# Convolution after attention: the scale moves into the splits, soft plus is spread over later groups, and only side taps are laid out in memory

## The chip, the cores and the metric

The kernel runs on one core of one Trainium2 chip. The metric is the device time of one execution, in microseconds, of which the median of several runs is taken.

## What is computed

The input x has 256 x 256 pixels of 128 channels in f32. The reference, cut to what matters here:

```python
# layer 0: gated row attention on a group norm of x
z  = layer_norm(gn(x)) * gamma + beta
q, k, v, g = z @ Wq, z @ Wk, z @ Wv, z @ Wg           # 4 heads of 32
attn = softmax(q k^T / sqrt(32) + (z @ Wb)^T + mask)  # along each image row
x = x + (sigmoid(g) * (attn @ v)) @ Wout
# layer 1: two circular 7x7 convolutions per channel, then a scan of 8 equal steps
y = gn(x)
gate_B = sigmoid(conv(y, gate_B_kernel));  b = conv(y, B_kernel) * gate_B
h = (1 - 0.5**8) * (softplus(b) + 1e-6)   # what the scan comes to in the kernel, up to the border pixels
x = x + h @ W_out + b_out
```

Pixels whose first gate differs from one half (a 7 x 7 patch round the corner of the image) are computed apart, in a small stage.

## The kernel before, in words

Six stages run one after the other, each with a block of programs for the engines and a barrier behind it: `first_stage` (statistics and weights), `norm_stage`, `attention_stage`, `corner_stage`, `conv_stage` and `output_stage`.

**Norm** goes over 128 steps of two image rows. TensorE transposes and centres, ScalarE squares and takes the reciprocal deviation, VectorE applies scale and gain, GpSimd adds beta. SyncE issues, by L366 `step`, a load of x every fourth step, one store of z (L356) a step and four small stores of the bias (L363) every fourth. The function `rows` (L328) writes the first 24 steps and the last 22 out with constants and puts 96 in a hardware loop of eight steps.

**Attention** goes over 256 image rows in the same manner (`rows`, L584: 8 written out, 240 in a loop of four rows, the rest written out). VectorE, ScalarE and TensorE share the work of a row; VectorE's L825 adds the residual from the tile `at_x`, which SyncE loads (L609), and its result is stored by SyncE twice (L615, L616). Each row's `step` on SyncE also calls `tables(i)` (L619): one DMA (L622) copies the flat kernels of one channel's high or low part from DRAM to DRAM, shifted once for each of 16 columns (`tapx`), and one (L624) does the like for the side taps (`sidex`). A row has 9 DMA issues on SyncE.

**Convolution.** Pixels are spread so that a partition is one of 8 x 16 positions in a block. Channels come in four chunks of 32, each with four strips, so there are 16 steps. For each step SyncE loads five pieces `cv_raw0..4` (L1184), GpSimd subtracts the mean (L1275) and multiplies by the scale (L1277), ScalarE copies each piece to f16 (`cv_xc` high, L1351), and VectorE takes the rest (low, L1354). The side columns and corners go from tile to tile by DMA (L1198, L1211, L1220). TensorE multiplies, for each channel, with taps in `cv_tk` (L1300) and side taps in `cv_ts` (L1309). Eight groups of four channels use four banks `cv_cp` in turn. TensorE first does the inside parts of groups 0 to 3, then their edges, then groups 4 to 7 one by one. For each group ScalarE takes the sigmoid (the gate, L1363) and VectorE the hidden product (L1417), which frees the bank. After groups 3 and 7, that is for each half of 16 channels, VectorE takes the magnitude (L1426), ScalarE loads a table and takes Exp and Ln (L1372, L1374), VectorE adds (soft plus, L1432), and ScalarE issues the store (L1378). High and low splits of the next step's five pieces stand ahead of gate 0 and of hidden product 0. At the start of a chunk SyncE loads the taps of eight channels at a time (`kernels`, L1223): eight DMAs of 133 KB (L1231), each to 16 partitions, and one of side taps (L1234), as soon as the last chunk has used that tile.

The order by hand on VectorE:

```python
for g in range(GPS):
    if more:
        for j in SPLIT_BEFORE.get(g, ()):
            split(dve, m, k, j, "low")
    hidden(m, k, g)
    if g % EGS == EGS - 1:
        magnitude(m, k, g // EGS)
        softplus(m, k, g // EGS)
```

Of the kernel before, what the change touches and what calls it, by code (L numbers as in the profile page):

```python
# [284 lines left out]
def norm_stage(nc, d, b):  # L285
# [11 lines left out]
    with ExitStack() as ctx:  # L297
# [26 lines left out]
        eps_ready, log_ready = sem("no_eps"), sem("no_log")  # L324
# [24 lines left out]
        def _(sp):  # L349
# [15 lines left out]

            def step(i, u, m):  # L366
# [5 lines left out]
                if within(i, u, 13) and (u - 13) % GROUP == GROUP - 1:  # L372
                    store_bias(i - 13, u - 13, m)

            rows(sp, step)
            for s in range(RING):
                sp.wait_ge(stored[s], NS // RING * 16)
            for s in range(2):
                sp.wait_ge(bias_out[s], NS // GROUP // 2 * (GROUP * 16))
# [137 lines left out]
def attention_stage(nc, d, b):  # L517
# [17 lines left out]
    with ExitStack() as ctx:  # L535
# [43 lines left out]
        tables_out = sem("at_tables")  # L579
# [23 lines left out]
        def _(sp):  # L603
# [15 lines left out]
            def tables(i):  # L619

                line, part = 2 * PITCH, SIDE * SPAN * SROW
                sp.dma_start(d["tapx"][:, :, ds(i, 1), :].rearrange("m t o k -> m t (o k)"),  # L622
                             bass.AP(d["flat"].tensor, i * FLAT, [[1, BW], [line, TAPS], [1, line]])).then_inc(tables_out, 16)
                sp.dma_start(d["sidex"][:, ds(i, 1), :].rearrange("(a j) o k -> a j (o k)", j=SIDE),  # L624
                             bass.AP(d["side"].tensor, i * part, [[SROW, BH + 2 * R], [SPAN * SROW, SIDE], [1, BH * SROW]]))\
                    .then_inc(tables_out, 16)

# [8 lines left out]
            def step(i, u):  # L636
# [7 lines left out]
                if before(i, N):  # L644
                    tables(i)

            rows(sp, step)
            sp.wait_ge(tables_out, N * 2 * 16)
# [461 lines left out]
def conv_stage(nc, d, b):  # L1110
# [19 lines left out]
    SIDES_P = ROWS_IN * SIDE  # L1130
    OWN = R * SIDE
# [3 lines left out]
    with ExitStack() as ctx:  # L1135
# [6 lines left out]
        raw = [sb(f"cv_raw{j}", [P, XP, WB, CCH]) for j in range(PIECES)]  # L1142
# [5 lines left out]
        tk = [sb(f"cv_tk{g}", [P, WROWS, TG, 2, 2, PITCH], F16) for g in range(TGS)]  # L1148
        h = [sb(f"cv_h{s}", [P, SUB, P]) for s in range(2)]
# [7 lines left out]
        stored = [sem(f"cv_stored{s}") for s in range(2)]  # L1157
        centred, scaled, high_ready, low_ready, zeroed = (sem(f"cv_{x}") for x in ("cen", "sca", "hi", "lo", "zero"))
# [3 lines left out]
        by_dve = sem("cv_bydve")  # L1162
# [9 lines left out]
        SPLIT_BEFORE = {0: tuple(range(PIECES))}  # L1172
# [3 lines left out]
        def _(sp):  # L1176
            sp.sem_inc(low_ready, PIECES)

            def load(q, s, j):

                hold(sp, low_ready, q * (STRIPS * PIECES) + (s * PIECES + j + 1), sp_passed)
                v = d["x1h"][ds(q + s // STRIPS, 1), (s % STRIPS * SROWS + j * XP) * BH:(s % STRIPS * SROWS + (j + 1) * XP) * BH].squeeze(0)
                v = v.rearrange("(a h) m b c -> h m a (b c)", h=BH).rearrange("h m a x -> (h m) a x")
                sp.dma_start(raw[j][:, :, :, :].rearrange("p a b c -> p a (b c)"), v).then_inc(raw_in[j], 16)  # L1184
# [6 lines left out]
            def sides(q, s):  # L1191
                k = s % 2
                hold(sp, low_ready, q * (STRIPS * PIECES) + ((s + 2) * PIECES), sp_passed)
# [29 lines left out]
            def kernels(q, g):  # L1223
# [3 lines left out]
                block = TG * 2 * 2 * PITCH  # L1227
# [39 lines left out]
        def _(pool):  # L1267
            def strip(q, m, pieces):
                mean, scale = (b[name][:, ds(q * CCH, CCH)].unsqueeze(1).to_broadcast([P, XP * WB, CCH])
                               for name in ("mean0", "xscale"))  # L1270
                for j in range(PIECES):
# [13 lines left out]
            for m in range(1, STRIPS):  # L1285
                strip(0, m, range(PIECES))
# [417 lines left out]
```

## Time and profile before

| what | us |
|---|---|
| median of 3 runs | 3703.39 (3702.59 to 3703.76) |
| the profiled execution: its own time | 3695.9 |
| its span | 3694.1 |
| norm, from the start of the stage to its last bias store | 116 to 465 |
| attention | 484 to 2456 |
| corner | 2456 to 2501 |
| convolution | 2501 to 3255 |
| output | 3259 to 3694 |

Over the span TensorE is busy 78%, VectorE 64%, ScalarE 61% and GpSimd 46%. Such shares are averages over stages with different limits; each stage has to be read by itself. In the profile's rows PE is TensorE, DVE VectorE, ACT ScalarE, POOL GpSimd and SP SyncE; a "q" behind an engine's name is its sequencer, which waits, branches and issues DMAs and does not count as busy. Tile names carry no buffer number.

### The profile page before, as it was taken

What the parts mean: (1) busy time and instruction counts of PE and PEld (TensorE: products, weight loads), DVE (VectorE), ACT (ScalarE), POOL (GpSimd) and SP (SyncE); (2) the same over time, 40 slices, a digit from 0 to 9 for tenths busy, and PEclk for the clock granted to TensorE, in tenths of its full rate; (3) what the DMA queues carried; (4) which work ended last, traced back from release to release, by engine and by line L of the source; (5) the groups of instructions that cost most, each with busy time, mean ns of one, the idle gap of its engine ahead of it and who ended that gap; (6) DMA issues with size and microseconds to landing.
All of it is one profiled execution on the core that took longest, in us unless ns stands there. A gap on an engine that the chain in (4) does not pass through costs nothing. (4 is left out here: it accounts for less than half of the span.)

```text
span 3694.1 us, 93331 instructions
## 1 busy us (share of the span) xinstructions
PE 2870.5 (78%) x25364; PEld 2186.3 (59%) x25364; DVE 2371.9 (64%) x6899; ACT 2240.4 (61%) x6015; POOL 1716.9 (46%) x1718
## 2 busy tenths in 40 slices
PE   0799979999999999999999999952768776735465
PEld 0344356666666666666666666642767776734454
DVE  8655557777777777777777777776667575612222
ACT  0577767777777777777777777751545554522122
POOL 0355624444444444444444444436858685413344
PEclk9999989999999999999999999985888888868899
DMA  9465423333333333333333333336574747466654
GB/s 392 153 204 197 170 67 71 71 70 71 71 71 71 70 71 71 71 71 71 71 71 71 71 71 71 71 73 138 181 188 161 196 147 190 129 245 248 251 189 184
DMA packets 635631, 473.29 MB, mean 128 GB/s; under 512 B 369233, under 2 KB 549950, under 8 KB 621566
## 3 DMA queue, kind: packets, MB, share of 16 engines
q1 hardware_dynamic: 627198, 369.57, 37.9%
q10 hardware_dynamic: 8352, 102.76, 7.1%
q8 instruction: 36, 0.59, 0.1%
q14 instruction: 45, 0.37, 0.0%
HBM read 275.17 MB, written 178.17 MB: 123 GB/s over the span
## 5 line engine op out<-in xcount | busy, mean ns | idle before, releaser
L876 ACT ACTIVATE at_p<-at_p,at_top 128x256 f32<-128x256 f32 x2048 | 1022.1, 500 | 446.3 <-DVE at_top L789 442.3
L789 DVE CUSTOM_DVE_ANT_0 at_p<-at_s,nbias 128x256 f32<-128x256 f32 x2048 | 763.6, 420 | 285.6 <-issue 147.5
L919 POOL TENSOR_TENSOR at_rb<-at_rec,half 128x256 f32<-128x256 f32 x256 | 157.6, 616 | 1106.6 <-DVE at_rec L804 1106.6
L709 PE MATMUL at_ptp<-ident,at_p 128*128 128x128 f32 x4096 | 576.6, 275 | 68.2 <-DVE at_pt L798 63.8
L1300 PE MATMUL cv_cp<-cv_tk,cv_xc 128*128 128x96 f16 (+1 forms) x4608 | 450.9, 255 | 165.1 <-DVE cv_h L1417 69.5
L709 PEld LDWEIGHTS at_ptp<-ident,at_p 128*128 128x128 f32 x4096 | 467.8, 141 | 143.7 <-ACT at_p L876 105.1
L1300 PEld LDWEIGHTS cv_cp<-cv_tk,cv_xc 128*128 128x128 f16 x4608 | 419.8, 155 | 179.0 <-issue 91.9
L876 ACT ACTIVATION_READ_ACCUMULATOR at_p<-at_p,at_top 128x1 f32 x2048 | 385.0, 188 | 0.0
L694 PE MATMUL at_s<-at_qk 32*128 32x256 f32 x4096 | 293.7, 399 | 85.2 <-ACT at_gate L868 83.4
L798 DVE COPY at_pt<-at_ptp 128x512 f32<-128x512 f32 x512 | 349.0, 682 | 1.0 <-PE at_ptp L709 1.0
L1275 POOL TENSOR_TENSOR cv_raw<-cv_raw,mean 128x1024 f32<-128x1024 f32 x78 | 241.5, 3096 | 215.3 <-DMA cv_raw<-x_halo 213.5
L1610 DVE TENSOR_TENSOR ou_res<-ou_res,ou_op 128x512 f32<-128x512 f32 x128 | 88.0, 687 | 341.4 <-POOL ou_res L1546 303.6
L884 ACT ACTIVATE at_pt<-at_ptp 128x512 f32<-128x512 f32 x512 | 295.5, 577 | 2.0 <-PE at_ptp L709 2.0
L1590 ACT ACTIVATE ou_ht<-ou_tp,ou_eps 128x512 f32<-128x512 f32 x128 | 88.0, 688 | 335.9 <-PE ou_tp L1569 335.9
L1546 POOL TENSOR_TENSOR ou_res<-ou_res,bout 128x512 f32<-128x512 f32 x128 | 165.0, 1290 | 259.2 <-DMA ou_res<-x_rows 259.1
L722 PE MATMUL at_or<-at_pt,at_v 128*32 128x256 f32 x4096 | 274.1, 385 | 1.8 <-ACT at_pt L884 1.3
L508 POOL TENSOR_SCALAR no_z<-no_z,beta 128x512 f32<-128x512 f32 x128 | 199.4, 1564 | 163.3 <-DVE no_z L485 163.3
L694 PEld LDWEIGHTS at_s<-at_qk 32*128 32x128 f32 x4096 | 198.0, 184 | 126.6 <-issue 126.2
L1559 PE MATMUL ou_op<-w,ou_ht 128*128 128x128 f32 x1024 | 151.2, 293 | 142.1 <-DVE ou_res L1610 122.4
L1277 POOL TENSOR_TENSOR cv_raw<-cv_raw,xscale 128x1024 f32<-128x1024 f32 x78 | 253.7, 3252 | 15.0 <-POOL cv_raw L1275 14.6
L1559 PEld LDWEIGHTS ou_op<-w,ou_ht 128*128 128x128 f32 x1024 | 131.1, 200 | 161.7 <-ACT ou_ht L1590 114.0
L1432 DVE SCALAR_TENSOR_TENSOR cv_h<-cv_h,cv_soft 128x2048 f32<-128x2048 f32 x32 | 108.3, 3383 | 171.3 <-ACT cv_soft L1374 171.3
(164 smaller groups left out, 5605.1 us busy)
## 6 DMA issues: line engine op xcount, KB each, us to landing
cv_raw<-x_halo SPq DMA_DIRECT2D x80, 512.0 KB, 6.9
st_x<-in_x_dram ACTq DMA_DIRECT2D x8, 4096.0 KB, 18.6
zn_transposed<-no_z SPq DMA_DIRECT2D x128, 256.0 KB, 2.1
at_znt<-zn_transposed SPq DMA_DIRECT2D x256, 128.0 KB, 2.2
at_x<-in_x_dram SPq DMA_DIRECT2D x512, 64.0 KB
x_rows<-at_x SPq DMA_DIRECT2D x512, 64.0 KB
x_halo<-at_x SPq DMA_DIRECT2D x512, 64.0 KB
hidden<-cv_h ACTq DMA_DIRECT2D x32, 1024.0 KB, 4.8
```

The lines of the kernel that those rows point to most:

```text
L508: pool.tensor_scalar(zt[u % RING][:, :], zt[u % RING][:, :], b["beta"][:, 0:1], None, ALU.add).then_inc(z_ready, 1)
L694: last = nc.tensor.matmul(s_ps[h][:, j, :], qk[u % RING][lo:lo + DH, 0, j * P:(j + 1) * P], qk[u % RING][lo:lo + DH, 1, :], start=True, st ...
L709: last = nc.tensor.transpose(pt_ps[h % 2][:, k, j * P:(j + 1) * P], probs[s][:, h, j, k * P:(k + 1) * P], b["ident"][:, :])
L722: last = nc.tensor.matmul(or_ps[lo:lo + DH, 0, :], v[u % RING][:, k, lo:lo + DH], pt[u % 2][h][:, k, :], start=(k == 0), stop=(k == WT - 1 ...
L789: last = dve.tensor_tensor_reduce(out=probs[u % 2][:, h, j, :], in0=s_ps[h][:, j, :], in1=b["nbias"][:, j, h, :], scale=1.0, scalar=3.0e38 ...
L798: dve.tensor_copy(pt[u % 2][h][:, :, :], pt_ps[h % 2][:, :, :]).then_inc(pt_odd, 1)
L876: last = act.activation(row, row, ACT.Exp, scale=-1.0, bias=top[u % 2][:, j, h:h + 1], accum_out=tot[u % 2][:, j, h:h + 1])
L884: act.activation(pt[u % 2][h][:, :, :], pt_ps[h % 2][:, :, :], ACT.Copy).then_inc(pt_even, 1)
L1275: pool.tensor_tensor(flat, flat, mean, ALU.subtract).then_inc(centred, 1)
L1277: pool.tensor_tensor(flat, flat, scale, ALU.mult).then_inc(scaled, 1)
L1300: last = nc.tensor.matmul(out[:, orow:orow + nr], blocks, tk[cl // TG][:, mr:mr + nr, cl % TG, part, :, 0:BW], start=last is None and cl % ...
L1559: last = nc.tensor.matmul(op[i % 2][:, (QW - 1 - j) * C:(QW - j) * C], ht[i % 2][:, j * P:(j + 1) * P], b["w2"][:, :], start=True, stop=True)
```

## The change

- `tables` leaves attention. The copy of taps by column (`tapx`) is gone altogether. The side taps are laid out by a new `side_taps` in norm, two DMAs a step.
- `cv_tk` has its axes in another order, and each tap DMA reads the flat kernels directly: 256 pieces of 532 bytes instead of 112 pieces of 1216 bytes.
- The five `cv_raw` tiles become one. GpSimd only subtracts the mean. The splits run per group of four channels and per half of the rows (six and four rows): ScalarE multiplies by that group's scale while it converts, VectorE multiplies again and subtracts, in 16 instructions each where there were five.
- Magnitude, Exp with Ln, and soft plus of a half move behind later groups, on both engines. The convolution programs of both engines are written out without loops.
- In the prologue VectorE no longer normalises two of the pieces, and zeroes two tap tiles ahead of the first split.

The core of the diff:

```diff
@@ norm_stage, sync
+            def side_taps(i):
+                part = SIDE * SPAN * SROW
+                for k in range(RP):
+                    sp.dma_start(d["sidex"][:, ds(i * RP + k, 1), :].rearrange("(a j) o k -> a j (o k)", j=SIDE),
+                                 bass.AP(d["side"].tensor, i * (RP * part) + k * part,
+                                         [[SROW, BH + 2 * R], [SPAN * SROW, SIDE], [1, BH * SROW]])).then_inc(sides_out, 16)
...
+                if within(i, u, 0):
+                    side_taps(i)
@@ attention_stage, sync
-                if before(i, N):
-                    tables(i)
@@ conv_stage
-        raw = [sb(f"cv_raw{j}", [P, XP, WB, CCH]) for j in range(PIECES)]
+        raw = sb("cv_raw", [P, XR, WB, CCH])
...
-        tk = [sb(f"cv_tk{g}", [P, WROWS, TG, 2, 2, PITCH], F16) for g in range(TGS)]
+        tk = [sb(f"cv_tk{g}", [P, TG, 2, WROWS, 2, PITCH], F16) for g in range(TGS)]
...
-                hold(sp, low_ready, q * (STRIPS * PIECES) + (s * PIECES + j + 1), sp_passed)
+                hold(sp, low_ready, q * (STRIPS * HS) + (s * HS + (0 if j < HALVES[0][1] else 1) + 1), sp_passed)
...
-                    taps = bass.AP(d["tapx"].tensor, q * (TGS * block) + g * block,
-                                   [[TAPS * 2 * C * 2 * PITCH, BW], [2 * C * 2 * PITCH, TAPS], [1, block]])
-                    sp.dma_start(tk[g][hm * BW:(hm + 1) * BW, BH - 1 - hm:BH - 1 - hm + TAPS]
-                                 .rearrange("p r c h k u -> p r (c h k u)"), taps).then_inc(tk_in[g], 16)
+                    taps = bass.AP(d["flat"].tensor, q * (CCH * 2 * FLAT) + g * TG * 2 * FLAT,
+                                   [[1, BW], [FLAT, TG * 2], [1, TAPROWS]])
+                    sp.dma_start(tk[g][hm * BW:(hm + 1) * BW, :, :, BH - 1 - hm:BH - 1 - hm + TAPS]
+                                 .rearrange("p c h r k u -> p (c h) (r k u)"), taps).then_inc(tk_in[g], 16)
@@ conv_stage, gpsimd
                         pool.tensor_tensor(flat, flat, mean, ALU.subtract).then_inc(centred, 1)
-                        hold(pool, centred, q * (STRIPS * PIECES) + (m * PIECES + (j + 1)), pool_passed)
-                        pool.tensor_tensor(flat, flat, scale, ALU.mult).then_inc(scaled, 1)
@@ conv_stage, the splits
-                eng.activation(x[:, 0], of, ACT.Copy).then_inc(high_ready, 1)
-                eng.tensor_tensor(x[:, 1], of, x[:, 0], ALU.subtract).then_inc(low_ready, 1)
+                        act.activation(x[:, 0], of, ACT.Identity, scale=scale).then_inc(high_ready, 1)
+                        last = dve.scalar_tensor_tensor(x[:, 1], of, scale, x[:, 0], ALU.mult, ALU.subtract)
@@ conv_stage, scalar
+            split_high(0)
+            for n in range(STEPS):
+                if n + 1 < STEPS:
+                    split_high(n + 1)
+                if n > 0:
+                    logarithm(n * SUBS - 1)
+                for g in range(GPS):
+                    gate(n, g)
+                    if g == 1 and n > 0:
+                        store(n * SUBS - 1)
+                    if g == 5:
+                        logarithm(n * SUBS)
+                store(n * SUBS)
@@ conv_stage, vector
+            for g in range(2):
+                zeros(g)
+            split_low(0)
+            for g in range(2, TGS):
+                zeros(g)
+            for n in range(STEPS):
+                if n + 1 < STEPS:
+                    split_low(n + 1)
+                for g in range(GPS):
+                    hidden(n, g)
+                    if g == 0 and n > 0:
+                        softplus(n * SUBS - 1)
+                    if g == 3:
+                        magnitude(n * SUBS)
+                    if g == 5:
+                        softplus(n * SUBS)
+                magnitude(n * SUBS + 1)
```

Here `SUBS` is 2: `n * SUBS` is the first half of step n's channels, `n * SUBS - 1` the second half of the step before.

## Rows read from the trace of the kernel before

**Rows 1.** SyncE's own waits, 484:2456 us (attention): releaser, us in total, times, longest.

```profile
SPq L86 <- PE at_s L680: 26.0, 9, 6.3
```

**Rows 2.** The engines' waits in the same stretch, those ahead of L825.

```profile
DVE at_x L825 <- DMA at_x<-in_x_dram: 86.0, 164, 1.8
...
DVE at_x L825 <- issue: 68.2, 61, 1.3
```

**Rows 3.** Windows: two stretches of attention, then three convolution steps.

```profile
core 0: us, PE busy (x) PEld busy (x) DVE busy (x) ACT busy (x) POOL busy (x), PEclk, DMA share, GB/s
515.49:543.20 27.71, 25.98 (x260) 20.80 (x256) 22.44 (x95) 23.45 (x80) 13.37 (x20) 1.00 0.37 81
1000.00:1031.10 31.10, 28.03 (x258) 20.48 (x258) 23.23 (x95) 23.81 (x80) 13.34 (x21) 1.00 0.32 71
2704.67:2757.83 53.16, 33.26 (x384) 31.71 (x385) 33.31 (x21) 27.09 (x24) 31.48 (x10) 0.79 0.87 194
2757.83:2805.30 47.47, 33.99 (x385) 33.02 (x385) 28.96 (x14) 19.11 (x19) 37.70 (x13) 0.79 0.67 198
2841.85:2881.34 39.49, 30.89 (x385) 30.40 (x385) 28.23 (x18) 22.91 (x21) 31.69 (x10) 0.89 0.50 160
```

**Rows 4.** SyncE's own waits, 166.2:419.4 us (norm's loop).

```profile
SPq L86 <- POOL no_z L508: 79.9, 72, 1.9
SPq L86 <- PE no_zp L393: 45.9, 24, 2.0
```

**Rows 5.** SyncE in order of time, norm: start, us, engine, line, tiles.

```profile
260.20 0.35 SPq L352 DMA_DIRECT2D next_x<-in_x_dram  x1
...
270.75 0.35 SPq L352 DMA_DIRECT2D next_x<-in_x_dram  x1
```

**Rows 6.** TensorE in order of time, starts on group 4 (idle before in brackets).

```profile
2580.75 1.33 PE L1300 MATMUL cv_cp<-cv_tk,cv_xc 128*128 128x256 f16 x9 [4.90 <-DMA cv_ts<-side_taps_by_pixel]
...
2757.83 1.34 PE L1300 MATMUL cv_cp<-cv_tk,cv_xc 128*128 128x256 f16 x9 [8.04 <-DMA cv_ts<-side_taps_by_pixel]
...
2805.30 1.33 PE L1300 MATMUL cv_cp<-cv_tk,cv_xc 128*128 128x256 f16 x9 [6.78 <-DVE cv_h L1417]
...
2881.34 1.34 PE L1300 MATMUL cv_cp<-cv_tk,cv_xc 128*128 128x256 f16 x9 [8.60 <-DVE cv_h L1417]
...
3196.72 1.34 PE L1300 MATMUL cv_cp<-cv_tk,cv_xc 128*128 128x256 f16 x9 [4.79 <-DVE cv_h L1417]
```

**Rows 7.** Instructions of the convolution's lines: count, duration ns min/median/max.

```profile
L1351 ACT ACTIVATE cv_xc<-cv_raw x80: 1038/1052/1073, 2513.9 to 3191.7; 128x1024 f16<-128x1024 f32 x80
L1363 ACT ACTIVATE cv_h<-cv_cp,kscale x128: 673/691/708, 2578.4 to 3243.4; 128x512 f32<-128x512 f32 x128
L1372 ACT ACTIVATE cv_soft<-cv_soft x32: 1909/1947/1970, 2585.6 to 3248.6; 128x2048 f32<-128x2048 f32 x32
L1426 DVE SCALAR_TENSOR_TENSOR cv_soft<-cv_h x32: 2291/3343/4436, 2581.9 to 3244.9; 128x2048 f32<-128x2048 f32 x32
L1432 DVE SCALAR_TENSOR_TENSOR cv_h<-cv_h,cv_soft x32: 2291/3998/4087, 2589.5 to 3252.4; 128x2048 f32<-128x2048 f32 x32
```

**Rows 8.** ScalarE and VectorE in order of time, end of a step.

```profile
2863.47 1.28 ACT L1371 ACT_TABLE_LOAD   x1 [4.77 <-DVE cv_soft L1426]
...
2872.73 7.89 DVE L1354 TENSOR_TENSOR cv_xc<-cv_raw,cv_xc 128x1024 f16<-128x1024 f32 x5
```

**Rows 9.** SyncE in order of time, one attention row.

```profile
2380.86 0.69 SPq L622 DMA_DIRECT2D taps_by_column<-flat_kernels  x1
2381.82 0.90 SPq L624 DMA_DIRECT2D side_taps_by_pixel<-side_taps  x1
2383.11 0.37 SPq L605 DMA_DIRECT2D at_znt<-zn_transposed  x1
```

**Rows 10.** The page's costliest groups, GpSimd's two operations: busy, mean ns.

```profile
L1275 POOL TENSOR_TENSOR cv_raw<-cv_raw,mean 128x1024 f32<-128x1024 f32 x78 | 241.5, 3096 | 215.3 <-DMA cv_raw<-x_halo 213.5
L1277 POOL TENSOR_TENSOR cv_raw<-cv_raw,xscale 128x1024 f32<-128x1024 f32 x78 | 253.7, 3252 | 15.0 <-POOL cv_raw L1275 14.6
```

More of the change, by code:

```diff
@@ L1367, in logarithm, with split_high @@
-            def logarithm(m, k, v):
-                n = m * (2 * SUBS) + (k * SUBS + v)
-                hold(act, mag_ready, n + 1, act_passed)
+            def split_high(n):
+                if n >= 2:
+                    act.wait_ge(group_done, (n - 1) * GPS + GPS)
+                for half in range(HS):
+                    act.wait_ge(centred, n * PIECES + HALVES[half][1])
+                    for gg in range(GPS):
+                        x, of, scale = parts(n, half, gg)
+                        act.activation(x[:, 0], of, ACT.Identity, scale=scale).then_inc(high_ready, 1)
@@ L1371, in logarithm, with gate @@
+            def gate(n, g):
+                i = n * SUBS + g // EGS
+                if g % EGS == 0 and i >= HR:
+                    act.wait_ge(stored[i % HR], i // HR * 16)
+                act.wait_ge(group_done, (n + 1) * GPS + g + 1)
+                act.activation(bank(n, g), cp[g % EGS][:, :, :, 0, :], ACT.Sigmoid, scale=b["kscale"][:, 0:1])\
+                    .then_inc(gate_done, 1)
+            def logarithm(i):
+                hold(act, mag_ready, i + 1, act_passed)
                 act.preload_act_table_set("natural_log_exp_and_others")
@@ L1400, in _, with store @@
-            for s in range(2):
-                act.sem_inc(stored[s], 16)
-            for j in range(PIECES):
-                split(act, 0, -1, j, "high")
-            steps(0, False)
-            with act.Fori(1, STEPS // 2 - 1) as m:
-                steps(m, False)
-            steps(STEPS // 2 - 1, True)
-            for s in range(2):
-                act.wait_ge(stored[s], STEPS * 16 + 16)
+            def store(i):
+                act.wait_ge(h_ready, i + 1)
+                v = i % SUBS
+                act.dma_start(d["h"][i // SUBS, :, v * SUB:(v + 1) * SUB, :], h[i % HR][:, :, :]).then_inc(stored[i % HR], 16)
@@ L1411, in _ @@
+            store(STEPS * SUBS - 1)
+            for r in range(HR):
+                act.wait_ge(stored[r], (STEPS * SUBS + HR - 1 - r) // HR * 16)
         @block.vector
         def _(dve):
[L1413 to L1418 removed]
@@ L1420, in magnitude, with split_low @@
[L1420 to L1426 removed]
+            def split_low(n):
+                for half in range(HS):
+                    for gg in range(GPS):
+                        x, of, scale = parts(n, half, gg)
+                        dve.wait_ge(high_ready, (n * HS + half) * GPS + gg + 1)
+                        last = dve.scalar_tensor_tensor(x[:, 1], of, scale, x[:, 0], ALU.mult, ALU.subtract)
+                    last.then_inc(low_ready, 1)
@@ L1475, in output_stage @@
+            softplus(STEPS * SUBS - 1)
 def output_stage(nc, d, b):
```

166 lines of the change are left out of this document (42 added, 124 removed).

## The prediction

> **What bounds the kernel now.** I read the windows by stage, the DMA queue's own waits, the engines' waits, then the order of time inside one convolution step. The change touches three stages, each with its own bound.
>
> *Attention (484 to 2456 us).* SyncE is the bound. It waits 26.0 us for its main releaser in 1972 us [rows 1]; the rest of the time it issues. The rows agree: VectorE stands 86.0 + 68.2 us ahead of the residual addition L825, whose inputs and buffers come and go by SyncE's DMAs [rows 2]. The strongest sign is the same work at two paces. The windows 515.49:543.20 and 1000:1031.10 hold four image rows each (80 ScalarE and 95 VectorE operations in both). The first lies in the rows written out with constants, where SyncE has less to compute, and takes 27.71 us, 6.93 a row; the second in the loop takes 31.10 us, 7.77 a row [rows 3].
>
> *Norm (116 to 465 us).* SyncE has room: over the 96 steps in the loop it waits 79.9 + 45.9 = 125.8 us of 253.2 [rows 4], so it works 127.4/96 = 1.33 us a step. The stage takes 10.55 us for four steps (260.20 to 270.75), 2.64 a step [rows 5].
>
> *Convolution (2500 to 3255 us).* A chain round VectorE and ScalarE. A clean step lasts 39.49 us, in which TensorE is busy 30.89 [rows 3]; TensorE then stands 8.60 us for a bank that VectorE has to empty [rows 6]. Ahead of that stand, one after the other, magnitude (3.34), table load (1.28), Exp and Ln (1.95 each), soft plus (4.00), five low splits (7.89), table, gate and hidden product [rows 7, 8]. Where a chunk of channels changes, the step takes 53.16 us with the DMA engines 0.87 busy [rows 3].
>
> **The change, part by part.**
>
> *Attention: both table DMAs leave SyncE.* From the first table issue at 2380.86 to the next load's at 2383.11 is 2.25 us [rows 9]: 0.96 to the side-tap issue, 1.29 from there to the load, of which about 0.1 is the load's own registers. That leaves 7.77 - 2.15 = 5.6 us of SyncE work a row, under 6.93. What is late next is what paces the constant rows: TensorE, busy 25.98 of 27.71 [rows 3]. The loop's window less the wait at L825 bounds it from above: 154.2 us over the 225 waits is 0.69 each, so four of them taken from 31.10 leave 28.36, 7.09 a row. Between 6.93 and 7.09 I take 7.0. 240 rows run in the loop and the first few still live on SyncE's lead; I count 236: 236 x 0.77 = **-182 us** (bounds -160 and -198).
>
> *Norm: two side-tap DMAs a step enter SyncE's queue*, 256 in all. One costs 1.29 - 0.1 = 1.18 us with its registers [rows 9]. Queued behind them are the z stores (VectorE waits for these eight steps later), the loads of x and the bias stores. SyncE then needs 1.33 + 2 x 1.18 = 3.69 us a step against 2.64 and becomes the bound: 96 x 1.05 = +101. The 24 leading steps have constants, about 0.91 an issue: 1.82 + 0.5 = 2.3 a step, close to the old pace, +5 for a start already late. At the end no side taps are left while everything else has caught up: -10. Sum **+96 us**. Bounds: an issue of 1.05 gives +70; one of 1.3 gives +120. The edit is not free in any case, since the cover was 1.31 us a step and it asks 2.36.
>
> *Convolution, VectorE and ScalarE.* GpSimd's multiplications (78 x 3.25 us) go, and at 3.10 each five subtractions [rows 10] take 15.5 us a step or less instead of 31, and data is centred long before its split. The high split becomes 16 ScalarE operations, eight of 384 and eight of 256 elements. From the 1052 ns at 1024 and 1947 at 2048 elements [rows 7] an element is 0.874 ns and the rest 157. With about 90 ns more for a scale by pointer (the gate's 691 ns at 512 elements against 605 on that line) and some 90 ns hidden back to back (gates follow each other at about 0.6 us), an operation takes 0.49 and 0.38: 8 x 0.87 = 7.0 to 7.3 us, where it was 5. The low split is 16 short operations, about 6.8 us, behind the high ones. What it gains is the order: soft plus and magnitude stand between the hidden products of other groups. Counting from T, TensorE's start on group 4: it has half its 30.9 us of work in groups 4 to 7, so gate 7 ends at T + 15.4 + 0.7, about 16.4 with the wait; high split to 23.7; table, Exp, Ln 5.2 to 28.9 (the low split ends at about 26.5 beside it); table 1.28 and gate 0.69 to 30.9; hidden 0 to T+31.7. TensorE alone needs 30.9. Waits that are new: the store behind gate 1 waits for soft plus, with gates 2 and 3 queued behind it, but hidden 2 is then done at about T+4 and group 6 starts at T+7.7; and a load of the first piece now waits for three pieces' low split, about 3 us, covered by the 15 us that centred data would lie ready. A GpSimd operation in VectorE's way costs soft plus up to 1.7 us (2.29 to 4.09 [rows 7]). I take 32.5, bounds 31 and 36.
>
> On one price a page speaks against this. The Trainium skill, "ScalarE: Activation LUTs", section "What ACT_TABLE_LOAD costs", has 186 ns plus 0.833 ns an element and 93 ns for each pointer operand. It would make the pair 0.60 + 0.49 us, the split 8.7 us and the sum about 20 us later over fifteen steps; the clean 1052 ns for 1024 elements agrees with its first two figures.
>
> *Convolution, chunk changes.* The tap tiles are now read from the flat kernels: 256 pieces of 532 B a DMA where it was 112 of 1216 B, the same bytes and the same eight issues. I cost it at nothing, since all of it goes to 16 partitions of the tile as before; below nothing is possible too (smaller pieces, but without the copy's 64 rows), from -5 to +25 us a chunk. The DMA engines did 0.87 x 53.16 = 46 us in that step and 0.67 x 47.47 = 32 in the next [rows 3]; the two steps can't shrink below these 78 us, so I take 82 us for the pair, 100.6 before, instead of 65. TensorE's waits for taps (8.04 us at group 4 [rows 6]) thus stay.
>
> From T of step 0 to that of step 7 it was 2881.34 - 2580.75 = 300.6 us [rows 6]: new, 36 + 2 x 32.5 and then 82 + 2 x 32.5 = 248, -52. From step 7 to 14 it was 315.4 [rows 6]: new 147 + 82 + 32.5 = 261.5, -54. Last step -1. The prologue has three fewer waits on GpSimd's scaling and zeroes two tap tiles first, so the second tap load is issued some 12 us earlier: -12. Sum **-120 us** (bounds -75 and -160).
>
> *Total.* -182 + 96 - 120 = -206. The profiled execution took 3695.9 us (span 3694.1), 7.5 below the median 3703.4; carried over, 3695.9 - 206 = 3490 there and 3703.4 - 206 = **3497 us** as a median.
>
> **The rivals.**
>
> *A, tap loads double.* Each 532 B piece costs like one of 1216 B, so a chunk's taps take twice the engine time at a place where the engines are already 0.87 busy [rows 3]. For it: the pieces start on 2 B boundaries and the tiles are filled 16 partitions at a time. Against it: bytes don't grow. The taps' share is the difference of the two steps, 46.2 - 0.50 x 39.49 = 26.5 us a chunk [rows 3], and twice that over four chunks adds 106: 3603.
>
> *B, attention has another floor.* With SyncE gone the loop rows settle at 7.45, since waits are worked out in registers there. For it: TensorE's busy time in the loop window is 28.03 against 25.98 [rows 3]. Against it: the durations of the single operations are equal. 236 x 0.32 = -76 instead of -182, 106 later: 3603 as well.
>
> *C, side taps are hidden in norm.* If their issue runs faster than in attention (under 0.65 us), the stage stays at 2.64: 3401. Against it, no other issue of so many short pieces in the trace is that short.
>
> *D, slower than before.* The splits read and write runs of four channels, and every engine pays for each run. A step has 8 x (96 + 64) = 1280 runs on ScalarE, all in the chain. All 206 us are lost at 13 us a step, 10 ns a run; at 12 ns it gives 3703 + 40 = 3745. For it: no operation in the trace reads SBUF in runs of four. Against it: the gate reads runs of 16 at no more than the pointer's price [rows 7]. By the Trainium skill, "SBUF — State Buffer", section "Door 1: The DMA port swizzle", a stride is free while each 16-byte line is used twice or more, which four f32 or four f16 fulfil; the sum goes without this.
>
> **How the numbers follow.** Forecast 0.72, A 0.09, B 0.10, C 0.05, D 0.04. The forecast's own range is 3430 (-198 + 85 - 160 = -273, attention and convolution at their far bounds and norm in part) to 3560 (-163 + 120 - 100 = -143). With room for a part of A and B, so that no more than two in ten is left out, it becomes 3430 to 3590; C, D and full A or B lie outside. A difference within 0.2% (7 us) is about what a measurement of this kernel can't tell from none: 0.02 falls there, 0.94 below, 0.04 above, from D.
>
> **What the next profile would show.** SyncE's waits in norm near zero, the stage at 3.7 us a step; in attention SyncE waiting over 1 us a row, no idle time at L825, four rows in 28.0; in the convolution steps of 32 to 33 us with ScalarE's table loads in the chain, TensorE's waits for tap tiles at chunk changes unchanged, GpSimd about 190 us busy. Wrong would be: SyncE still waiting in norm (C), loop rows over 7.2 (B), split operations above 0.6 us (D), tap waits over 15 us (A).

## The result and the profile after

| what | before | after |
|---|---|---|
| median (four runs each, same chip) | 3703.57 (3702.59 to 3705.8) | 3599.64 (3593.78 to 3600.82) |
| the profiled execution: its own time, its span | 3695.9, 3694.1 | 3599.79, 3597.8 |
| attention, first to last residual addition | 1950.1 | 1745.9 |
| start of attention (first residual addition) | 508.55 | 619.24 |
| convolution, hidden product 0 of step 0 to that of step 15 | 648.4 | 659.2 |

The ratio is 0.9715, with a 95% interval of 0.9699 to 0.9732. The kernel is faster by 104 us; 206 were forecast, and the result lies 10 us above the range. Attention gave 204 us, norm took 111, and the convolution, from which I expected 120, gave some 3: counted at hidden product 0 of a step, as in the table, its prologue ends 15 us earlier relative to attention and its steps take 11 us more; counted at TensorE's start on group 4, as in [rows 6], the prologue ends 6 us earlier and steps 0 to 14 take 4 us more.

**Attention and norm.** SyncE's own waits in the changed kernel, the two largest of VectorE in the attention stretch (which answer to [rows 1, 2]), two windows of four image rows (the first holds the same four rows, written out with constants, as the first of [rows 3]; the second lies in the loop), and SyncE in order of time in norm's loop.

```profile
SPq L86 <- PE at_s L678: 358.2, 250, 8.1
...
DVE at_p L787 <- issue: 146.4, 134, 1.2
DVE at_p L787 <- PE at_s L692: 128.8, 122, 3.0
```

```profile
626.16:653.87 27.71, 25.99 (x260) 20.80 (x256) 22.45 (x93) 23.45 (x80) 13.36 (x20) 1.00 0.34 78
1000.00:1027.50 27.50, 26.23 (x258) 20.77 (x257) 22.55 (x93) 23.43 (x81) 13.33 (x21) 1.00 0.33 76
```

```profile
308.84 0.36 SPq L352 DMA_DIRECT2D next_x<-in_x_dram  x1
...
323.77 0.37 SPq L352 DMA_DIRECT2D next_x<-in_x_dram  x1
...
330.57 2.09 SPq L370 DMA_DIRECT2D side_taps_by_pixel<-side_taps  x2
333.02 0.39 SPq L356 DMA_DIRECT2D zn_transposed<-no_z  x1
333.70 2.03 SPq L370 DMA_DIRECT2D side_taps_by_pixel<-side_taps  x2
...
339.17 0.36 SPq L352 DMA_DIRECT2D next_x<-in_x_dram  x1
```

SyncE waits for TensorE in 250 of the 256 rows, 1.4 us each; the residual addition (now L823) has no idle time before it but 0.8 us, once. A loop row takes 27.50/4 = 6.88 us, where it took 7.77. The rows written out with constants at the start of the stage take 27.71 us for four, exactly as before [rows 3]: SyncE had not held them, with both table DMAs in its queue. In norm SyncE no longer waits at all in the loop, against [rows 4]; the two side-tap issues fill the time between its other DMAs, and four steps take 14.93 and 15.40 us, where it was 10.55 [rows 5].

**Convolution.** Windows of the changed kernel: the two steps at the first change of chunk, then the two clean steps behind them (the columns are those of [rows 3]); TensorE's starts with idle time at that change; and the operations of the convolution's lines (count, ns min/median/max), which answer to [rows 7, 10].

```profile
2602.14:2657.54 55.40, 33.87 (x384) 32.15 (x385) 29.54 (x33) 26.58 (x34) 8.26 (x4) 0.78 0.93 168
2657.54:2702.96 45.42, 34.91 (x384) 33.73 (x385) 22.54 (x24) 24.39 (x30) 20.18 (x7) 0.80 0.80 218
2702.96:2743.17 40.21, 32.26 (x388) 31.14 (x385) 30.05 (x29) 25.52 (x32) 11.60 (x6) 0.86 0.47 154
2743.17:2778.78 35.61, 30.73 (x385) 30.27 (x385) 25.07 (x29) 25.39 (x32) 15.93 (x6) 0.90 0.57 159
```

```profile
2602.14 1.35 PE L1284 MATMUL cv_cp<-cv_tk,cv_xc 128*128 128x256 f16 x9 [5.46 <-DVE cv_h L1400]
2636.94 7.86 PE L1284 MATMUL cv_cp<-cv_tk,cv_xc 128*128 128x256 f16 x72 [12.07 <-DMA cv_ts<-side_taps_by_pixel]
...
2657.54 1.34 PE L1284 MATMUL cv_cp<-cv_tk,cv_xc 128*128 128x256 f16 x9 [8.03 <-DMA cv_ts<-side_taps_by_pixel]
...
2668.82 0.95 PE L1284 MATMUL cv_cp<-cv_tk,cv_xc 128*128 128x256 f16 x9 [1.86 <-DMA cv_ts<-side_taps_by_pixel]
```

```profile
L1345 ACT ACTIVATE cv_xc<-cv_raw,xscale x256: 484/562/668, 2419.4 to 3092.4; 128x384 f16<-128x384 f32 x64, 128x256 f16<-128x256 f32 x64
L1394 DVE SCALAR_TENSOR_TENSOR cv_xc<-cv_raw,xscale,cv_xc x256: 467/494/2789, 2426.1 to 3095.6; 128x384 f16<-128x384 f32 x64, 128x256 f16<-128x256 f32 x64
L1414 DVE SCALAR_TENSOR_TENSOR cv_h<-cv_h,cv_soft x32: 2279/2294/10984, 2496.1 to 3155.7; 128x2048 f32<-128x2048 f32 x32
L1272 POOL TENSOR_TENSOR cv_raw<-cv_raw,mean x80: 2334/2414/7135, 2412.4 to 3066.0; 128x1024 f32<-128x1024 f32 x80
```

The pair of steps at the change lasts 55.40 + 45.42 = 100.8 us. It lasted 100.6 before [rows 3]: nothing of the shorter work on VectorE, ScalarE and GpSimd shows in it. TensorE stands 12.07 + 8.03 + 1.86 us for tap tiles. The clean steps are 40.21 and 35.61 us, where I had 32.5.

**Two new waits in the steps.** ScalarE in order of time in the clean step that starts at 2743.17; after it the place where soft plus is slow, in the step before: VectorE, ScalarE, GpSimd.

```profile
2746.44 0.33 ACTq L1367 DMA_DIRECT2D hidden<-cv_h  x1
2746.81 1.27 ACT L1353 ACTIVATE cv_h<-cv_cp,kscale 128x512 f32<-128x512 f32 x2 [3.91 <-DVE cv_h L1414]
2754.01 1.28 ACT L1353 ACTIVATE cv_h<-cv_cp,kscale 128x512 f32<-128x512 f32 x2 [5.93 <-DMA hidden<-cv_h]
...
2763.32 7.41 ACT L1345 ACTIVATE cv_xc<-cv_raw,xscale 128x384 f16<-128x384 f32 x16 [0.20 <-issue]
```

```profile
2702.12 10.95 DVE L1414 SCALAR_TENSOR_TENSOR cv_h<-cv_h,cv_soft 128x2048 f32<-128x2048 f32 x1
...
2713.47 1.27 ACT L1353 ACTIVATE cv_h<-cv_cp,kscale 128x512 f32<-128x512 f32 x2 [11.48 <-DVE cv_h L1414]
...
2699.16 11.76 POOL L1272 TENSOR_TENSOR cv_raw<-cv_raw,mean 128x1024 f32<-128x1024 f32 x5 [12.69 <-DMA cv_raw<-x_halo]
```

First: the store of a half is issued only after its soft plus, which now stands behind hidden product 0 (2746.44). With two hidden tiles gate 4 writes the tile that this store reads, so it waits for the landing, 5.93 us, and starts at T + 10.84, where T = 2743.17 is the start of group 4 as in the prediction. Behind it in ScalarE's order stand gate 5, the table loads, Exp and Ln of the first half (6.5 us together) and gates 6 and 7, and only then the split, at T + 20.15. Second: at 2702.12 soft plus takes 10.95 us, in step with the end of GpSimd's five subtractions (2699.16 + 11.76 = 2710.92), and the store behind gate 1, with gates 2 and 3 behind it, stands 11.48 us. Four of the 32 soft plus are like this, one in each chunk (10.9 to 11.0 us each), and the step behind each of them is one of the four long clean steps (40.0 to 41.1 us; the other three take 35.6 to 36.2).

### The profile page after: what moved, and what is told of

The parts are those of the page before. It is cut to its first block and busy times, and to the rows that moved or that the text cites. A ratio compares the mean times of both kernels' runs of the same rounds, so it can differ in the third digit from the quotient of the medians.

```text
span 3597.8 us, 91799 instructions
## 1 busy us (share of the span) xinstructions
PE 2806.8 (78%) x25364; PEld 2221.5 (62%) x25364; DVE 2296.3 (64%) x7071; ACT 2264.4 (63%) x6191; POOL 1448.6 (40%) x1642
## 5 line engine op out<-in xcount | busy, mean ns | idle before, releaser
L787 DVE CUSTOM_DVE_ANT_0 at_p<-at_s,nbias 128x256 f32<-128x256 f32 x2048 | 754.3, 415 | 276.0 <-issue 147.2
L707 PE MATMUL at_ptp<-ident,at_p 128*128 128x128 f32 x4096 | 533.5, 273 | 1.8 <-ACT at_pt L882 1.3
L1272 POOL TENSOR_TENSOR cv_raw<-cv_raw,mean 128x1024 f32<-128x1024 f32 x80 | 223.1, 2817 | 476.7 <-DMA cv_raw<-x_halo 476.7
L487 DVE TENSOR_SCALAR no_y<-no_zp,gn_col 128x512 f32<-128x512 f32 x128 | 103.4, 809 | 245.4 <-PE no_yc L414 156.3
L1400 DVE SCALAR_TENSOR_TENSOR cv_h<-cv_cp,kscale,cv_h 128x512 f32<-128x512 f32 x128 | 92.6, 747 | 210.7 <-ACT cv_h L1353 210.7
```

Of the source, the lines that this page charges most:

```text
L707: last = nc.tensor.transpose(pt_ps[h % 2][:, k, j * P:(j + 1) * P], probs[s][:, h, j, k * P:(k + 1) * P], b["ident"][:, :])
L787: last = dve.tensor_tensor_reduce(out=probs[u % 2][:, h, j, :], in0=s_ps[h][:, j, :], in1=b["nbias"][:, j, h, :], scale=1.0, scalar=3.0e38 ...
L1272: pool.tensor_tensor(flat, flat, mean, ALU.subtract).then_inc(centred, 1)
```

## The experiments

The theory after the first reading: the convolution's gain was lost to three things of the change, the store behind the late soft plus, GpSimd's unbroken run, and the tap tiles' transfers. The rivals: one of them alone, the spread of soft plus as such, or a floor that was there before. Times are of one run each beside the 3599.64 of the changed kernel (whose own runs spread over 7 us; the kernel before, run again beside the experiments, took 3694.95 to 3710.01), the last run in three rounds. The steps tell more. For every run they are the same reading: the time from one start of TensorE on group 4 to the next, as in [rows 6]. "First" is step 0 to 1, "clean" the mean of seven steps away from a change of chunk, "pair" the mean of the three pairs at one.

| run | us | first | clean | pair | step 0 to 14 |
|---|---|---|---|---|---|
| before | 3703.57 | 47.4 | 37.9 | 101.1 | 616.0 |
| predicted | 3497 | 36 | 32.5 | 82 | 509.5 |
| after | 3599.64 | 44.8 | 38.6 | 101.7 | 619.7 |
| e4_side_attn | 3494.69 | 45.3 | 38.6 | 102.7 | 623.6 |
| e6_gap | 3582.89 | 44.5 | 35.8 | 101.8 | 600.3 |
| e6b_unrolled | 3600.6 | 44.4 | 38.5 | 101.1 | 617.4 |
| e8_old_order | 3601.41 | 45.4 | 37.8 | 103.6 | 621.0 |
| e5b_hr3 | 3567.31 | 44.5 | 36.5 | 97.5 | 592.3 |
| e5a_one_ts | 3571.82 | 43.3 | 37.5 | 96.5 | 594.9 |
| e5c_hr3_gap | 3545.0 | 42.4 | 33.6 | 97.5 | 569.9 |
| e11_tapx | 3579.26 | 41.5 | 38.4 | 95.2 | 596.1 |
| e10_tiny_taps | 3502.62 | 44.2 | 35.7 | 76.5 | 523.5 |
| b10_tiny_before | 3650.9 | 48.8 | 37.9 | 85.0 | 569.4 |
| e10c_all | 3481.06 | 42.5 | 33.7 | 75.5 | 505.1 |
| e12_best | 3457.18 | 44.2 | 34.7 | 99.5 | 585.6 |

**Side taps in attention instead of norm.** The norm loop loses its two DMAs a step, an attention row gets one.

```diff
-                if within(i, u, 0):
-                    side_taps(i)
...
+                if before(i, N):
+                    side_taps(i)
```

> The changed kernel with the side taps laid out in attention again, one DMA a row, and none in norm. If SyncE's issue is what costs norm its 110 us, norm returns to 2.64 us a step. If SyncE bound attention before and one table DMA (1.18 us) on top of 5.6 us a row still fits under 6.9 us, attention stays at 6.9 us a row; the whole is then near 3600 - 110 = 3490 us. Rival: the attention rows gain only with both table DMAs gone (the loops of the other engines or the DMA engines were the matter); then rows go back to 7.3 or more and the whole stays near 3600.

Measured: 3494.69 us, 105 less. Four attention rows, and SyncE's own waits in attention from 500 us to 2200 us:

```profile
1000.00:1027.50 27.50, 26.23 (x259) 20.78 (x257) 22.55 (x93) 23.44 (x81) 13.35 (x21) 1.00 0.34 79
```

```profile
SPq L86 <- PE at_s L686: 39.8, 63, 5.5
```

From the first to the last residual addition it is 1745.9 us, as in the changed kernel. SyncE's reserve was just enough: its waits fell from 342.9 us (in a stretch of the same 1700 us of the changed kernel's attention) to 39.8, so one issue fits and two, as before the change, didn't. The norm term was therefore avoidable, nearly in full.

**A pause between GpSimd's subtractions.** The loops are written out, and each subtraction waits for the semaphore of the one before it, which orders nothing new.

```diff
+                    if n + j > 0:
+                        pool.wait_ge(centred, n * PIECES + j)
                     pool.tensor_tensor(flat, flat, mean, ALU.subtract).then_inc(centred, 1)
```

> The changed kernel, but GpSimd waits before each subtraction for the semaphore of its own one before, as it did between subtraction and multiplication in the kernel before, and its program is written out. Theory P (port): soft plus stands up to 10.95 us because GpSimd's five subtractions follow without a break and VectorE can't get in between; with the break soft plus takes at most 4.1 us, the third steps fall from 41 to about 36 us and three further ones by 2 to 4 us: -25 to -40 us. Theory S (store): the steps are held by gate 4 waiting for the store of the second half; then soft plus gets shorter but steps by less than 2 us each, -10 us at most in all.

Measured: 3582.89 us. VectorE's soft plus and GpSimd at the place shown above:

```profile
2697.68 4.05 DVE L1416 SCALAR_TENSOR_TENSOR cv_h<-cv_h,cv_soft 128x2048 f32<-128x2048 f32 x1
...
2694.71 16.25 POOL L1274 TENSOR_TENSOR cv_raw<-cv_raw,mean 128x1024 f32<-128x1024 f32 x5 [11.84 <-DMA cv_raw<-x_halo]
```

GpSimd's five take longer (16.25 instead of 11.76 us) and soft plus 4.05 instead of 10.95. The step of 40.2 us becomes 35.8, and so do the three others that were long; the short clean steps and the pairs don't move. The gain of 17 us is thus less than the 25 to 40 I expected. The control has the same written-out loop without the wait:

> Control for the run in which GpSimd waits for its own previous subtraction: the changed kernel with GpSimd's loop written out in the same way, but without that wait. If the pause between its subtractions brought the 17 us, this one stays at 3597 to 3602 us, and the soft plus behind hidden product 0 still takes up to 11 us. If the written-out loop brought them, 3580 to 3586 us.

Measured: 3600.6 us. So the pause brings it, not the loop's form.

**The old order of soft plus, with the new splits.** Magnitude, table load, Exp, Ln and soft plus go back behind groups 3 and 7.

```diff
                 for g in range(GPS):
                     hidden(n, g)
-                    if g == 0 and n > 0:
-                        softplus(n * SUBS - 1)
-                    if g == 3:
-                        magnitude(n * SUBS)
-                    if g == 5:
-                        softplus(n * SUBS)
-                magnitude(n * SUBS + 1)
+                    if g % EGS == EGS - 1:
+                        magnitude(n * SUBS + g // EGS)
+                        softplus(n * SUBS + g // EGS)
```

> The changed kernel with magnitude, Exp, Ln and soft plus put back right behind groups 3 and 7 on both engines, and the stores where they were; splits, taps and norm stay as changed. If the spread of soft plus is worth what was forecast for it, clean steps become about 39 us and the convolution 40 to 60 us longer (3650). If the spread brings nothing, because the store and the port take back what it gives, the whole stays within 15 us of 3600. If it harms at chunk changes, it is shorter than 3600.

Measured: 3601.41 us, clean steps 37.8 against 38.6, pairs 103.6 against 101.7. As it stands in the change, the spread brings nothing measurable: what it takes out of the chain, its two waits put back.

**Three hidden tiles, and its control.** The third tile needs room, so one tile of side taps is filled once: both runs leave out the side taps of later channels and 15 transfers of 252 KB. The first has three hidden tiles, the control two.

```diff
-    HR = 2
+    HR = 3
...
-        ts = [sb(f"cv_ts{g}", [SIDES_P, TG, 2, BH * 2, 2, R], F16) for g in range(TGS)]
+        ts = [sb("cv_ts0", [SIDES_P, TG, 2, BH * 2, 2, R], F16)] * TGS
```

> The changed kernel with three hidden tiles in turn instead of two. To have the room, one tile of side taps serves all channels and is filled once (the side taps of later channels are left out, and with them 15 transfers of 252 KB). Theory S: gate 4's waits for the store (93 us in all) vanish, clean steps fall from 35.6 to about 33 us, and the step behind a chunk change (52 us) by 8 to 10: -60 to -80 us in all. Theory P: the waits vanish but the time goes to soft plus's own waits: -20 us or less. The missing transfers alone are worth about 3 us of the DMA engines a chunk, up to -12 us.

> Control for the run with three hidden tiles: the changed kernel with one tile of side taps filled once and still two hidden tiles (leaves out the side taps of later channels, 15 transfers of 252 KB). If the third tile brought the 32 us of that run, this one lies within 8 us of the changed kernel, 3592 to 3600 us, with steps of 40 and 36 us away from the chunk change. If it was the transfers, it lies near 3567 us and only the steps at the chunk change are shorter.

Measured: 3567.31 and 3571.82 us. My reading of the first run, that the third tile brought 32 us, was wrong: 28 came from the transfers left out (in the steps, 16 at the three pairs, 8 at clean steps, two of which missed the slow soft plus, and 1 at the first step), and 4 from the tile. ScalarE's waits in the convolution, first the control, then the run with three tiles:

```profile
ACT cv_h L1354 <- DMA hidden<-cv_h: 98.7, 15, 11.0
ACT cv_h L1354 <- DVE cv_h L1415: 69.3, 15, 11.6
```

```profile
ACT cv_h L1354 <- PE cv_cp L1292: 104.6, 37, 9.3
ACT cv_h L1354 <- DVE cv_h L1415: 74.3, 15, 11.7
```

The 98.7 us of waits for the store vanish and waits for TensorE take their place, so nearly nothing is gained while GpSimd's run and the pairs still hold the steps: where a clean step is not held by soft plus it goes from 36 to 33.5 us, but the pairs give back a microsecond each on average (96.5, then 97.5), and in the step behind the first change of chunk the slow soft plus appears (41.0 us) where the control had missed it (36.2).

**Both.** The same with GpSimd's pause.

> The changed kernel with three hidden tiles, one tile of side taps filled once (leaves out the side taps of later channels and their 15 transfers), and GpSimd waiting for its own previous subtraction. Alone these gave -32 and -17 us. If the two waits (a gate for the store's landing, the store for a soft plus that stands behind GpSimd's unbroken run) are two causes, the gains add: about 3551 us. If the second is only a cause of the first, the third tile has already hidden it: about 3565 us. Steps away from the chunk change 33 to 35 us, at the change still 49 + 41 or more, since the taps are untouched.

Measured: 3545.0 us, all seven clean steps 32.1 to 34.0; the gains add, as they would for two separate causes (3551 expected). With both waits gone the clean step is within 1.1 us of the 32.5 I had computed; the pair still lasts 97.5.

**The bytes of the taps.** From the second chunk on a tap transfer brings one channel of eight, with every issue and wait kept.

```diff
+                few = TG if isinstance(q, int) and q == 0 else 1
                 for hm in range(BH):
...
-                                   [[1, BW], [FLAT, TG * 2], [1, TAPROWS]])
+                                   [[1, BW], [FLAT, few * 2], [1, TAPROWS]])
```

> The changed kernel, but from the second chunk on each tap transfer brings one channel of eight instead of eight (it leaves out the taps of the other channels, so the result of chunks 1 to 3 is not the reference's; every transfer, wait and matmul is still issued). It prices the bytes of the taps at the three chunk changes. If the tap transfers' time sets the pair of steps there (52.1 + 40.9 us in the changed kernel, and 48.0 ahead of it), the pair falls to the 82 us of my prediction, three times some 12 to 18 us: 3545 to 3565 us in all, and TensorE's waits for taps go. The rival, that the steps at the change are set by ScalarE's and VectorE's queues (gates behind the store, soft plus behind the gates), expects the pair to stay within 5 us of what it is: 3585 to 3600 us.

Measured: 3502.62 us, 97 less, twice what I expected. The windows of the pair, TensorE's starts with idle time in it, and what is left of its waits for taps in the whole convolution:

```profile
2597.01:2635.46 38.45, 32.70 (x384) 31.65 (x385) 24.90 (x29) 25.36 (x32) 10.26 (x4) 0.86 0.56 169
2635.46:2674.82 39.36, 32.87 (x384) 32.30 (x385) 23.05 (x29) 25.38 (x32) 17.70 (x7) 0.85 0.72 228
```

```profile
2620.25 6.00 PE L1285 MATMUL cv_cp<-cv_tk,cv_xc 128*128 128x256 f16 x72 [0.91 <-DVE cv_h L1401]
...
2635.46 1.34 PE L1285 MATMUL cv_cp<-cv_tk,cv_xc 128*128 128x256 f16 x9 [3.41 <-DVE cv_h L1401]
```

```profile
PE cv_cp L1285 <- DMA cv_ts<-side_taps_by_pixel: 7.1, 1, 7.1
```

The pair falls from 101.7 to 76.5 us. A small part is the granted clock, 0.86 and 0.85 here against 0.78 and 0.80: TensorE's busy time in the pair goes from 68.8 to 65.6 us. Clean steps gain too (35.7 against 38.6, in each chunk the first of them): ScalarE's longest wait for soft plus is 4.5 us there, where it was 11.5. I take it that the next pixels land earlier and GpSimd's run then misses soft plus; that cause is argued, not shown.

**The same in the kernel before.** One tap row of seven from the second chunk on.

> The kernel before, but from the second chunk on each tap transfer brings one tap row of seven (it leaves out the other rows, so chunks 1 to 3 are not the reference's; all transfers, waits and matmuls stay). It gives the price of the taps' bytes in the kernel before, which was 97 us in the changed one (3599.8 to 3502.6). If both kernels stand against the same floor at the chunk change, so that the change's gain was hidden under the taps' transfer, the bytes cost the kernel before clearly less, 25 to 60 us, its pair of steps falls from 100.6 to about 85 us, and without the taps' bytes the change would bring the convolution 60 us or more. If they cost it about as much (85 us or more), the taps don't explain why the change brought the convolution nothing, and the cause is in the change's own waits alone.

Measured: 3650.9 us, some 52 less than before. Its pair:

```profile
2704.22:2744.06 39.84, 33.23 (x384) 32.52 (x385) 28.97 (x18) 22.88 (x21) 31.73 (x10) 0.84 0.62 191
2744.06:2789.20 45.14, 31.45 (x385) 30.74 (x385) 32.88 (x18) 22.92 (x21) 39.80 (x13) 0.84 0.56 186
```

This is the run that decides. With a small part of the taps' bytes the change shortens the pair from 85.0 to 76.5 us and steps 0 to 14 from 569.4 to 523.5, by 46 us. With all of them both kernels stand at 101 and 102. The pair was held by the tap transfers already before, and most of the engines' work that the change removed was hidden under them; the next run shows how much was not.

**Pieces of 1216 bytes again.** The main taps are laid out in memory by one DMA per attention row (from the first to the last residual addition 1745.9 us, as in the changed kernel) and loaded as before.

```diff
-                    taps = bass.AP(d["flat"].tensor, q * (CCH * 2 * FLAT) + g * TG * 2 * FLAT,
-                                   [[1, BW], [FLAT, TG * 2], [1, TAPROWS]])
+                    taps = bass.AP(d["tapx"].tensor, q * (TGS * block) + g * block,
+                                   [[TAPS * 2 * C * 2 * PITCH, BW], [2 * C * 2 * PITCH, TAPS], [1, block]])
```

> The changed kernel with the main taps laid out in memory again, one DMA per attention row, and loaded in pieces of 1216 bytes as before; the side taps stay in the norm loop. It prices the 532-byte pieces. Attention should not lengthen (one table DMA per row, as in the run that moved the side taps there: rows 6.8 to 7.0 us). If the shorter pieces cost what their engine time says, some 10 us of the 16 DMA engines per chunk, up to 10 us come back at each of three chunk changes: 3570 to 3590 us. If the pieces are hidden behind the queues of ScalarE and VectorE, nothing: 3595 to 3603 us. If reading the taps in the old layout costs TensorE, clean steps get longer than 36.1 us.

Measured: 3579.26 us, 20 less: pairs 95.2, first step 41.5. The edit also puts the axes of the tap tile back in their old order; clean steps are unchanged (38.4), so this costs and brings nothing that shows. TensorE's waits for taps:

```profile
PE cv_cp L1294 <- DMA cv_ts<-side_taps_by_pixel: 55.1, 8, 12.4
```

That is the kernel before's level (56.2 us there), against 78.0 us with the 532-byte pieces. "The same bytes, at nothing" was wrong by some 6.5 us a pair. With the old pieces the pair of the changed kernel is 95.2 us against 101.1 of the kernel before: 6 us of the engines' shorter work do come out of it, and the short pieces took just these back. It is still 13 us above the 82 I had.

**All causes together.** Small tap transfers, one tile of side taps, three hidden tiles, the pause; it leaves out what those runs leave out.

> The same three edits and the small tap transfers (leaves out most taps of chunks 1 to 3 and the side taps of later channels). If store, soft plus and taps are all that keeps the convolution from the steps I predicted, every step falls to 32 to 34 us and the 15 steps from the first hidden product on to about 500 us (659 in the changed kernel): about 3440 us. If the loads of the next chunk's pixels or the splits bound the steps by themselves, the change of chunk stays over 40 us a step and the total over 3480 us.

Measured: 3481.06 us, steps 0 to 14 in 505.0 us, clean steps 33.7, pairs 75.5, which is no step over 40.5 us. The total stayed 41 us above my 3440: the first step (42.5) keeps 9 us over a clean step, and each pair 8 over two. The loads of the next pixels and side columns are still there; that they are the cause was not tested.

**A version that beats both.** Side taps in attention, the pause, soft plus of the second half ahead of hidden product 0, and its store behind gate 0.

```diff
                 if n > 0:
+                    softplus(n * SUBS - 1)
                 for g in range(GPS):
                     hidden(n, g)
-                    if g == 0 and n > 0:
-                        softplus(n * SUBS - 1)
```

> The changed kernel with the side taps laid out in the attention rows (one DMA each, none in the norm loop: -105 us alone), GpSimd's pause (-17 us alone) and the soft plus of the second half ahead of hidden product 0, its store behind gate 0 instead of gate 1. The first two added give 3478 us. If the store's time of issue is what gate 4 waits for, the third brings a further 5 to 15 us: 3463 to 3473 us. If soft plus ahead of hidden 0 delays the bank's release to TensorE by as much as it gives, 3478 to 3485 us.

Measured: 3457.18 us (3452.82 to 3458.59), ratio to before 0.9335 (0.9318 to 0.9352). The third edit brings about 20 us, more than the 5 to 15 I expected, if the other two add up to the 3478 I took. It moves soft plus and the store at once, and no run has only one of them.

```profile
ACT cv_h L1363 <- PE cv_cp L1302: 98.1, 30, 12.1
ACT cv_h L1363 <- DMA hidden<-cv_h: 66.5, 9, 9.8
```

Gates wait for a store's landing 9 times instead of 15, 66.5 us instead of 93.2. The pairs stay at 99.5.

## Why the prediction was wrong

*What bounds the kernel.* Right for attention and norm. For the convolution I read two regimes correctly, but took the pair at a change of chunk for one more chain of VectorE and ScalarE with busy DMA engines beside it.

*Attention, -182.* -204 measured, past my bound of -198. The mechanism is right and the size was off: I took 7.0 us a row between 6.93 and 7.09, and it is 6.88. The constant rows that gave 6.93 were rightly read as free of SyncE (they take 27.71 us for four in both kernels), but they are the first of the stage, and the rows behind them turned out 0.05 us shorter.

*Norm, +96.* +111, within the bounds of 70 to 120. SyncE became the bound as forecast, at 3.73 to 3.85 us a step where I had 3.69. Against before, its load of x is 11 us late at the first of the loop (187.1 against 175.7) and 117 at the last (536.0 against 418.7), and the last bias store 111 (575.1 against 464.4). So the steps ahead of the loop cost 11 us where I had 5, the loop 106 where I had 101, and the end gave back 7 where I had 10.

*Prologue, -12.* -6, counted as I counted, at T of step 0 (after the last residual addition 122.1 us before, 116.2 now). The second tap load is issued 12 us earlier, as forecast, but TensorE then stands 7.2 us for a tap tile ahead of T; in the run with pieces of 1216 bytes T comes 11 us earlier.

*Convolution, -120: the step that failed.* From step 0 to 14 I had 509.5 us and it took 619.7. The 110 us are 59 at the three pairs (101.7 against 82), 42 at seven clean steps (38.6 against 32.5) and 9 at the first (44.8 against 36), of which the long pieces give back 3 and the rest was not taken apart.

The first error is the sentence "the two steps can't shrink below these 78 us, so I take 82 us for the pair", with "I cost it at nothing". Busy time of the DMA engines is a lower bound, and I set the pair four above it. The pair of before stood 22 above it, and as the two runs with small tap transfers show, it did so because of the taps: 101 with them, 85 with a seventh of their bytes. So the step that failed is the overlap at the change of chunk: I let the tap transfers run beside the engines' work down to the 78 us of the DMA engines, and they hold the pair at 101. The DMA engines' own work in the pair also grew, from 78.1 to 0.93 x 55.40 + 0.80 x 45.42 = 87.9 us, and all of the growth is the taps': the difference to the runs with a seventh or an eighth of their bytes is 78.1 - 50.0 = 28 us before and 87.9 - 49.9 = 38 after. "I cost it at nothing" was 20 us over the kernel.

The second error is the clean step. I had named the store's wait for soft plus, but not that gate 4 waits for the store's landing. From the split on the working holds: from its start to the next T I had 31.7 - 16.4 = 15.3 us and it took 2778.78 - 2763.32 = 15.46. The split only starts at T + 20.15 instead of T + 16.4. The other part is soft plus: "costs soft plus up to 1.7 us" was read from a trace in which GpSimd paused for 0.18 us between its operations (its 2.29 and 4.09 make it 1.8); without the pause it cost up to 8.7, in four of the seven clean steps. The pause alone brings the clean step from 38.6 to 35.8 us, and both waits removed to 33.6, which is 35 of the 42 us.

*The splits' price.* High split 7.41 us where I had 7.0 to 7.3, low split 7.49 where I had 6.8. The Trainium skill, "ScalarE: Activation LUTs", section "What ACT_TABLE_LOAD costs", gave 8.7 in the prediction. The same section also states that ACTIVATEs that follow each other overlap by about 93 ns; with that left in, its figures give 0.91 us a pair and 7.2 us for the split (an estimate), and the trace, 0.93 and 7.41, agrees. The page did not speak against my price; I had left out one of its figures.

*The rivals.* A (3603) had the right place, the tap loads at the change of chunk, and the result lies 3 us beside its number, but not its mechanism: the taps' DMA time grew 1.36-fold, not twofold, which the run with long pieces prices at 20 us. That the time came so near A's number is luck. B, another floor for attention at 7.45 a row, did not occur (6.88), nor C: the side taps weren't hidden in norm. D did not occur: no price per run of four channels that reaches 10 ns. (D's upper time adds up to 3743 and not 3745.) The forecast missed by 103 us because the convolution fell 117 short, with attention 22 better and norm 15 worse (sums of the profiled executions, of which that of before lay 7.7 us under its median).

## What to carry to other kernels

Before a chain of engines is shortened, ask in which of its steps a transfer ends at the same time: here two steps whose DMA engines were 0.87 and 0.67 busy kept their length, and a run in which that transfer carries a fraction of its bytes prices it at once, in the kernel before as well. An operation that is moved later takes its store along, and the first writer of the same tile then waits for the landing; follow the buffer round, not only the queue. And an experiment with two edits needs the control with one, or the smaller one gets the credit.

## What the runs showed of the hardware

- GpSimd operations with nothing between them held off VectorE's soft plus, an operation with two inputs in SBUF, until their end: 10.95 us, in four of 32 cases, where with a semaphore wait between them it took 4.05, and the whole kernel 17 us less. The Trainium skill, "SBUF — State Buffer", section "Who interferes with whom", has such an operation contend with a GpSimd operation that reads SBUF. The trace agrees, and shows in addition that it then waited not for one of them (2.3 us) but for the rest of the run: it starts beside the second of the five and ends 2.2 us after the fifth.
- The same 133 KB to 16 partitions in pieces of 532 bytes instead of 1216 raised the DMA engines' work in the first pair of steps from 80.3 us (0.86 x 54.16 + 0.79 x 42.74) to 87.9, and the pairs from 95.2 to 101.7 on average.
- Once SyncE had room, attention rows whose waits are worked out in registers took 6.88 us, no longer than rows written out with constants (6.93).
